# Recommender block: index work in the prologue, the features' copy, and the last step of the loop rearranged

### What does this kernel compute?

```python
def reference(dense, idx, W0, b0, W1, b1, W2, b2, tables, Wp, bp):
    # dense [2048, 13], idx [26, 2048], tables [26, 6250, 128], all float32 but idx (int32)
    h = relu(dense @ W0 + b0)                      # 13 -> 512
    h = relu(h @ W1 + b1)                          # 512 -> 256
    mlp = h @ W2 + b2                              # 256 -> 128
    emb = vmap(lambda tbl, i: tbl[i])(tables, idx) # an index past the end is clamped, a negative one wraps
    T = concatenate([mlp[:, None, :], transpose(emb, (1, 0, 2))], axis=1)   # [2048, 27, 128]
    Z = einsum('bnd,bmd->bnm', T, T)
    row, col = triu_indices(27, k=1)
    return concatenate([mlp, Z[:, row, col]], axis=1) @ Wp + bp             # [2048, 512]
```

### Which lines change?

Three things. (1) In the prologue the index operations with two SBUF operands become operations with one, the second operand being a scalar for each partition or a scratch tile in PSUM (the memory of `gram_ps`); `hot_row` is computed in three parts (step 0, steps 1 to 3, steps 4 to 7), and the first two `hot_set`s are made after the first part. (2) ScalarE writes `features` for the next step in the odd tile, after its third group, and not at the head of the step. (3) The loop runs over 7 steps, and the eighth is written out behind it without the `hot_set`s, `hot_rows` and features of a ninth.

```diff
--- before.py
+++ after.py
@@ -97,14 +97,14 @@
         table = sb("table", [P, PICKED])
         table_plus = sb("table_plus", [P, PICKED, TILES])
         row_idx = sb("row_idx", [P, PICKED, TILES], i32)
-        limits = sb("limits", [P, 3])
+        limits = sb("limits", [P, 4])
         near_clamped = sb("near_clamped", [1, STEPS, P])
         near_wrapped = sb("near_wrapped", [1, STEPS, P])
         near_start = sb("near_start", [1, STEPS, P], i32)
         cut_i = sb("cut_i", [P, CUTS], i32)
         cut_row = sb("cut_row", [P, CUTS])
         hot_raw = sb("hot_raw", [P, BATCH], i32)
-        hot_row = sb("hot_row", [P, STEPS + 1, SLOTS, P])
+        hot_row = sb("hot_row", [P, STEPS, SLOTS, P])
         hot_table = sb("hot_table", [CUT, CUTS, D])
         hot = sb("hot", [P, RING * SET, SLOTS * P])
         near_raw = hot[0:1, 0:BATCH // (SLOTS * P), :].rearrange("a r c -> a (r c)").bitcast(i32)
@@ -303,7 +303,7 @@
                         mm = pe.matmul(dst, w2_sb[:, k, :], h1[:, k, :], start=(k == 0), stop=(k == K1 - 1))
                 mm.then_inc(mlp_done, 1)
 
-            with pe.Fori(0, STEPS) as i:
+            def step(i, more):
 
                 for s in range(SLOTS):
                     for k in range(GROUPS):
@@ -312,7 +312,7 @@
                             mlp_block(i, k)
                             if k < SETS - AHEAD:
                                 hot_rows(i, (AHEAD + k) * SET, (AHEAD + k + 1) * SET)
-                        else:
+                        elif more:
 
                             hot_rows(i + 1, BESIDE * (k + 1), min(BESIDE * (k + 2), AHEAD * SET - 2))
                         pe.wait_ge(gathered[s][k], 16 * len(pool_tables(s, k)) * (i + 1))
@@ -339,17 +339,17 @@
                     pe.wait_ge(out_copied, SLOTS * i + s + 1)
                     pe.wait_ge(wp_loaded, 16 * (2 + len(WP_LOADS)))
                     pe.matmul(out_ps[:, :], vecT[s][:, :, 0], wp_mlp[:, :], start=True, stop=False)
-                    if s == 0:
+                    if s == 0 and more:
                         hot_rows(i + 1, 0, BESIDE - 1)
-                    else:
+                    elif more:
                         hot_rows(i + 1, AHEAD * SET - 2, AHEAD * SET - 1)
                     pe.wait_ge(packed, SLOTS * i + s + 1)
                     for c in range(CHUNKS):
                         mm = pe.transpose(pair_ps[0:PAIRS, c, :], pairs[:, c, :], ident[:, :])
                     mm.then_inc(pairs_done, 1)
-                    if s == 0:
+                    if s == 0 and more:
                         hot_rows(i + 1, BESIDE - 1, BESIDE)
-                    else:
+                    elif more:
                         hot_rows(i + 1, AHEAD * SET - 1, AHEAD * SET)
                     pe.wait_ge(ones_ready, 2)
                     pe.wait_ge(pairs_copied, SLOTS * i + s + 2)
@@ -358,6 +358,10 @@
                         mm = pe.matmul(out_ps[:, :], pairT[0:k, c, :], wp_pair[0:k, c, :],
                                        start=False, stop=(c == CHUNKS - 1))
                     mm.then_inc(projected, 1)
+
+            with pe.Fori(0, STEPS - 1) as i:
+                step(i, True)
+            step(STEPS - 1, False)
 
         @block.scalar
         def _(act):
@@ -384,6 +388,8 @@
                 act.wait_ge(denseT_done, h + 1)
                 act.activation(denseT[0:FEATURES, h * 4 * P:(h + 1) * 4 * P], dense_ps[h % 2][0:FEATURES, :],
                                ACT.Copy).then_inc(denseT_copied, 1)
+            act.wait_ge(denseT_copied, TILES // 4)
+            act.activation(features[:, :], denseT[:, 0:SLOTS * P], ACT.Copy).then_inc(features_ready, 1)
             act.wait_ge(mlp_loaded, MLP_LOADS * 16)
 
             def mlp_copy(i, c):
@@ -401,10 +407,7 @@
                         act.activation(vecT[s][:, :, 0], src[:, s * P:(s + 1) * P], ACT.Identity,
                                        bias=b2_sb[:, 0:1]).then_inc(mlp_copied, 1)
 
-            with act.Fori(0, STEPS) as i:
-                act.wait_ge(denseT_copied, TILES // 4)
-                act.activation(features[:, :], denseT[:, bass.ds(i * (SLOTS * P), SLOTS * P)], ACT.Copy)\
-                    .then_inc(features_ready, 1)
+            def step(i, more):
                 for s in range(SLOTS):
                     for k in range(GROUPS):
                         g = GROUPS * s + k
@@ -416,6 +419,9 @@
                             m = len(group_tables(k))
                             act.activation(vecT[s][:, :, 1 + GROUP * k:1 + GROUP * k + m].rearrange("d b n -> d n b"),
                                            trans_ps[1][:, 0:m, :], ACT.Copy).then_inc(copied_act, 1)
+                        if s == 1 and k == 2 and more:
+                            act.activation(features[:, :], denseT[:, bass.ds((i + 1) * (SLOTS * P), SLOTS * P)],
+                                           ACT.Copy).then_inc(features_ready, 1)
                         if s == 0 and k == SETS - AHEAD:
 
                             act.wait_ge(hot_used, SETS * (i + 1))
@@ -438,6 +444,10 @@
                     act.wait_ge(out_copied, SLOTS * i + s + 2)
                     act.dma_start(out_rows[bass.ds(SLOTS * i + s, 1), :, :].rearrange("a p n -> (a p) n"),
                                   out_sb[s][:, :]).then_inc(stored[s], 16)
+
+            with act.Fori(0, STEPS - 1) as i:
+                step(i, True)
+            step(STEPS - 1, False)
             for s in range(SLOTS):
                 act.wait_ge(stored[s], 16 * (STEPS + 1))
 
@@ -445,10 +455,9 @@
         def _(dve):
             for first in (copied_dve, turned, pairs_copied, near_free):
                 dve.sem_inc(first, 1)
-            dve.memset(limits[:, 0:1], 0.0).then_inc(limits_ready, 1)
-            dve.memset(limits[:, 1:2], float(VOCAB)).then_inc(limits_ready, 1)
-            dve.memset(limits[:, 2:3], float(-VOCAB)).then_inc(limits_ready, 1)
-            zero, wrap, floor = (limits[:, k:k + 1] for k in range(3))
+            for k, value in enumerate((VOCAB - 1, -VOCAB, 0, VOCAB)):
+                dve.memset(limits[:, k:k + 1], float(value)).then_inc(limits_ready, 1)
+            last_row, floor, zero, wrap = (limits[:, k:k + 1] for k in range(4))
             dve.wait_ge(table_i_ready, 1)
             dve.tensor_copy(table[:, :], table_i[:, :]).then_inc(table_ready, 1)
             dve.wait_ge(table_ready, 1)
@@ -469,42 +478,24 @@
             dve.memset(pairT[:, :, :], 1.0).then_inc(ones_ready, 1)
 
             near = near_raw.rearrange("a (p i s) -> a i p s", i=STEPS, s=SLOTS)[:, :, :, ROW_SLOT]
-            dve.wait_ge(limits_ready, 3)
+            dve.wait_ge(limits_ready, 4)
             dve.wait_ge(near_loaded, 16)
-            dve.scalar_tensor_tensor(out=near_clamped[:, :, :], in0=near, scalar=float(VOCAB - 1),
-                                     in1=floor[0:1, :].unsqueeze(2).to_broadcast([1, STEPS, P]),
-                                     op0=ALU.min, op1=ALU.max).then_inc(near_step, 1)
+            scratch = gram_ps[:, :, :].rearrange("p a b -> p (a b)")
+            under = scratch[0:1, 0:STEPS * P].rearrange("a (i p) -> a i p", i=STEPS)
+            dve.tensor_scalar(near_clamped[:, :, :], near, last_row[0:1, :], floor[0:1, :], ALU.min, ALU.max)\
+                .then_inc(near_step, 1)
             dve.wait_ge(near_step, 1)
-            dve.scalar_tensor_tensor(out=near_wrapped[:, :, :], in0=near_clamped[:, :, :], scalar=0.0,
-                                     in1=wrap[0:1, :].unsqueeze(2).to_broadcast([1, STEPS, P]),
-                                     op0=ALU.is_lt, op1=ALU.mult).then_inc(near_step, 1)
+            dve.tensor_scalar(under, near_clamped[:, :, :], zero[0:1, :], wrap[0:1, :], ALU.is_lt, ALU.mult)\
+                .then_inc(near_step, 1)
             dve.wait_ge(near_step, 2)
             dve.scalar_tensor_tensor(out=near_wrapped[:, :, :], in0=near_clamped[:, :, :], scalar=float(BY_ROW * VOCAB),
-                                     in1=near_wrapped[:, :, :], op0=ALU.add, op1=ALU.add).then_inc(near_step, 1)
+                                     in1=under, op0=ALU.add, op1=ALU.add).then_inc(near_step, 1)
             dve.wait_ge(near_step, 3)
-            dve.scalar_tensor_tensor(out=near_start[:, :, :], in0=near_wrapped[:, :, :], scalar=float(ROW_BYTES),
-                                     in1=zero[0:1, :].unsqueeze(2).to_broadcast([1, STEPS, P]),
-                                     op0=ALU.mult, op1=ALU.add).then_inc(near_step, 1)
+            dve.tensor_scalar(near_start[:, :, :], near_wrapped[:, :, :], zero[0:1, :], float(ROW_BYTES),
+                              ALU.add, ALU.mult).then_inc(near_step, 1)
 
             dve.wait_ge(cut_i_ready, 1)
             dve.tensor_copy(cut_row[:, :], cut_i[:, :]).then_inc(cut_ready, 1)
-            hot_flag = hot_raw[:, :].bitcast(fp32)
-            row = hot_row[:, 0:STEPS, :, :].rearrange("q i s p -> q p (i s)")
```

(48 more changed lines are left out.)

### Where does the old version spend its time?

The page is one execution under the profiler, slowest core; times in us unless marked ns, Lnnn a source line. Parts: engine busy times, 40 slices in busy tenths (PEclk is TensorE's granted clock), DMA queues, the critical chain, the costliest instruction groups (busy, mean ns, idle before and its releaser), DMA issues.

```text
span 527.9 us, 15823 instructions
## 1 busy us (share of the span) xinstructions
PE 443.8 (84%) x5778; PEld 329.9 (62%) x5778; DVE 233.8 (44%) x548; ACT 121.3 (23%) x197; POOL 381.5 (72%) x400
## 2 busy tenths in 40 slices
PE   4089988798988989798978989889896989889796
PEld 2077756476655857477664867557574776658573
DVE  6966425252444416252441525435162534425343
ACT  2001322122322223113321222123131133212231
POOL 6977777777777777777777777777777777777710
PEclk9579999999999999989997999989999999989999
DMA  9963343433334333433434334343344334343310
GB/s 210 251 111 56 55 70 63 74 53 54 73 53 73 54 55 71 74 55 53 73 55 71 55 53 75 52 73 58 51 75 71 56 51 73 55 74 56 51 35 20
DMA packets 23325, 36.83 MB, mean 70 GB/s; under 512 B 11824, under 2 KB 13744, under 8 KB 23183
## 3 DMA queue, kind: packets, MB, share of 16 engines
q0 software_dynamic: 12544, 25.72, 32.8%
q1 hardware_dynamic: 5492, 4.84, 4.0%
q10 hardware_dynamic: 5276, 6.13, 3.7%
HBM read 32.45 MB, written 4.19 MB: 69 GB/s over the span
## 4 chain that ended last, share of the span: by engine, by line
PE 74%; DVE 10%; ACT 7%; issue 6%; DMA 1%; ACTq 1%; SPq 0%; DVEq 0%
PE hot_ps L281 34%; PE gram_ps L336 12%; PE out_ps L358 9%; PE trans_ps L324 8%; PE mlp_ps L299 5%; PE mlp_ps L296 4%; DVE prod L545 3%; ACT pairs L433 2%; DVE pairT L547 2%; PE pair_ps L348 2%; ACT vecT L401 1%; ACT prod L426 1%; ACT out_sb L437 1%; DVE hot L513 1%; DMA raw_idx<-in_r_emb_indices_dram 1%
## 5 line engine op out<-in xcount | busy, mean ns | idle before, releaser
L255 POOL DMA_INDIRECT rows<-in_L_rec_emb_tables_dram,row_idx x392 | 380.6, 971 | 121.5 <-issue 118.7
L281 PE MATMUL hot_ps<-hot,hot_table 125*128 125x256 f32 x850 | 220.6, 399 | 16.4 <-DVE hot L513 16.2
L281 PEld LDWEIGHTS hot_ps<-hot,hot_table 125*128 125x128 f32 x850 | 159.7, 198 | 58.1 <-issue 34.9
L513 DVE TENSOR_SCALAR hot<-hot_row,cut_row 125x256 f32 (+1 forms) x435 | 134.5, 374 | 44.9 <-PE hot_ps L281 44.9
L529 DVE COPY vecT<-trans_ps 128x512 f32<-128x512 f32 (+1 forms) x56 | 59.5, 1063 | 137.2 <-PE trans_ps L324 137.2
L417 ACT ACTIVATE vecT<-trans_ps 128x512 f32<-128x512 f32 (+1 forms) x56 | 60.4, 1079 | 97.9 <-PE trans_ps L324 95.5
L336 PE MATMUL gram_ps<-vecT 128*27 128x27 f32 x4096 | 57.8, 194 | 23.6 <-ACT vecT L401 7.7
L336 PEld LDWEIGHTS gram_ps<-vecT 128*27 128x27 f32 x4096 | 47.6, 104 | 37.6 <-issue 18.8
L324 PE MATMUL trans_ps<-ident,rows 128*128 128x128 f32 x400 | 63.5, 277 | 0.0
L324 PEld LDWEIGHTS trans_ps<-ident,rows 128*128 128x128 f32 x400 | 51.8, 144 | 10.8 <-issue 0.8
L358 PE MATMUL out_ps<-wp_pair,pairT 117*128 117x512 f32 (+1 forms) x96 | 47.2, 629 | 3.5 <-DVE pairT L547 3.5
(11 more groups left out here) (44 smaller groups left out, 120.9 us busy)
## 6 DMA issues: line engine op xcount, KB each, us to landing
rows<-in_L_rec_emb_tables_dram SPq DMA_DIRECT2D x1024, 0.5 KB
rows<-in_L_rec_emb_tables_dram,row_idx POOLq DMA_INDIRECT x392, 3.4
out_dram<-out_sb ACTq DMA_DIRECT2D x16, 256.0 KB, 2.6
hot_table<-in_L_rec_emb_tables_dram SPq DMA_DIRECT2D x5, 560.0 KB
hot_raw<-in_r_emb_indices_dram ACTq DMA_DIRECT2D x1, 1024.0 KB, 9.2
w_sb<-in_L_rec_W_dram ACTq DMA_DIRECT2D x1, 512.0 KB
wp_pair<-in_L_rec_Wp_dram SPq DMA_DIRECT2D x14, 26.0 KB
hot_table<-in_L_rec_emb_tables_dram SPq DMA_DIRECT2D x5, 65.0 KB
```

Of the source, the lines that this page charges most:

```text
L255: pool.indirect_dma_start(out=rows[s][:, n, :], out_offset=None, in_=table_rows, in_offset=bass.IndirectOffsetOnAxis(ap=row_idx[:, n, t:t ...
L281: mm = pe.matmul(hot_ps[:, 0:SLOTS * P], hot_table[:, c, :], hot[0:CUT, c % (RING * SET), :], start=(c == 0), stop=(c == CUTS - 1))
L513: made = dve.tensor_scalar(hot[0:CUT, (q % RING) * SET + k, :], hot_row[0:CUT, bass.ds(i, 1), :, :].rearrange("q i s p -> q (i s p)"), cut ...
```

### How long did it take before?

| what | value |
|---|---|
| median time of 3 runs | 531.36 us (528.87 to 533.26) |
| the profiled execution's own time | 529.67 us |
| its span | 527.9 us |
| TensorE matmuls, busy | 443.8 us (84%) |
| VectorE, busy | 233.8 us (44%) |
| ScalarE, busy | 121.3 us (23%) |
| GpSimd, busy | 381.5 us (72%) |
| chain that ended last | TensorE 74%, VectorE 10%, ScalarE 7%, issue 6% |
| SyncE's issues of single rows | 1024, from 35.37 us on, for 467.92 us |

### What was expected?

GpSimd's gathers were to bound the kernel: last gather 492.0 + 3.4 landing + 0.8 transpose and copy + 12.1 tail = 508.3 us span. With the 1.8 to 3.5 us by which times exceed the span, 511 us, range 507 to 518.

### Did it help?

The edit saved 2.8% of the run time.

The changed kernel takes 515.83 us (median of 4 runs, 515.40 to 517.87) beside 531.38 us before: ratio 0.9718, 95% interval 0.967 to 0.9766, 15.6 us less. The profiled execution took 517.87 us with a span of 515.8; the other three took about 2 us less.

A forecast was written before the change was run, and what follows sets the result against it.

The forecast's parts named there:

- GpSimd would set the end: End of kernel: the last gather near 492.0 us sets a span of 508.3 us; TensorE alone would end at 506.8.
- the features leave the chain and 14.6 us of waits go: TensorE at L296: writing features in the odd tile removes 14.6 us of waits; the write at 467.73 leaves the chain.
- one-source operations give the gathers back: GpSimd's gathers, nearly all in the prologue: index operations with one SBUF source return about 10.5 us; last gather near 492.
- that term: Gathers' busy time: 380.6 us against 392 x 0.944 = 370.0, so about 10.5 us lost and to be returned.
- the earlier first product brings only 0.5 us: TensorE's start: earlier hot rows worth up to 8 us, counted 0.5 because the first odd tile needs 128 single rows.
- dropping the products is worth 6 us to TensorE: TensorE's last tiles: about 8.8 us of next products dropped in tile 15, copies give back some 3: gain 6.
- its strongest way to the other side: Gathers held as before and the straight last step stopping for instructions several times: about 529 us; chance within 1% 0.04.
- The tail of 12.1 us: From the start of the gram products to the end: 12.1 us, taken from the kernel before.

### Why the prediction held, and where its steps missed

The prediction was 511 us in a range of 507 to 518; measured were 515.83 us, from 531.38.

**The main cause.** Two chains of nearly equal length ran side by side, TensorE's work and GpSimd's gathers, and the change shortened both. The copy of the features in the odd tile takes the wait at the head of each step off TensorE's chain (14.6 us in all); alone in the old kernel it brings 531.0 to 521.4 us, where the gathers stop it. The shorter index work lets the gathers end 8.3 us earlier (last one at 494.28 us, not 502.56); together with the copy, in the looped kernel, that gives 512.9 us, 16.8 less than the 529.75 us of the kernel before on the same chip. The last step written out gives 2 to 3 us back, to 515.8. Each of the first two parts is needed: with the features back at the head the kernel took 531.5 us (no gain), with the old index work 524.7 us. Both still had the last step written out; the new index work alone, in the looped kernel, was not run.

**That GpSimd would set the end: right.** The chain of the changed kernel is gathers from 311.75 us up to 493 us, and TensorE waits for them at the transposes.

**That the features leave the chain and 14.6 us of waits go: right.** The waits at that line are 0.0 after.

**That one-source operations give the gathers back: the gain came, the reason was wrong, and that it came is in part luck, as the same edit also made the operations short.** I put the loss down to two SBUF sources. With two sources in the new short parts the last gather started only 0.5 us later. With two sources and all 2048 rows in one operation it started at 498.65 us, 4.4 us later than in the changed kernel. With one source and the clamp as one operation of 2.00 us, one gather took 2.62 us. What counts among these index operations is how long one lasts whose operands all lie in SBUF, since a gather that meets it early waits for its end; those with an operand in PSUM blocked none. As a rule for all operations in SBUF it does not hold: a MEMSET of 1.76 us lay over a whole gather of 0.94. The new order of dimensions helps too: two of the three whole-batch operations took 2.29 us in it, against 3.60 and 3.83. The Trainium skill, page "SBUF — State Buffer", section "SBUF: two separate sides", says that VectorE and GpSimd share a pair of ports that one of them locks for a whole instruction, VectorE when it runs in a 2-port mode or, against a GpSimd operation that reads SBUF, when it has two SBUF inputs. The trace agrees on the whole instruction: gathers ended 0.7 to 0.8 us after the operation. By this page one SBUF source is no protection where the operation runs in a 2-port mode; whether the 2.00 us clamp did, no trace here shows.

**The size of that term: 10.5 us forecast, 8.3 measured.** I took the excess over 0.944 us for every gather as gone; 2.2 us of it stayed (372.2 - 370.0), 1.7 of it in six gathers of 1.05 to 1.52 us in the prologue. The operations that form the gathers' own row numbers still have two SBUF sources, and two of these gathers lie beside them.

**That the earlier first product brings only 0.5 us: right in kind.** TensorE waits 4.8 us in the first odd tile for single rows. With the features at the head, so that TensorE alone set the end, the first MLP product came 8.5 us earlier than in the kernel before (32.84 us, not 41.33), and the first one of the second step 0.4 us later (102.74, not 102.36): the wait for the single rows, 5.6 us there, and what followed took all of it.

**That dropping the products is worth 6 us to TensorE and nothing is lost by it: wrong.** Where TensorE did set the end, with the features at the head, the stretch from tile 14's last transpose to the end took 38.0 us without the products, 36.7 with them in the kernel before. Where the gathers set it, the products fit into the wait for the gathers: with them back, tile 15's gram products start at 498.89 us, without them at 499.04. The step written out is code that runs once, and TensorE pauses in it, 1.66 us in the gram products of tile 15. With the products kept in the straight code the pause (2.20 us) and the time (516.2 us) stay, and with the loop over all 8 steps both go (512.9 us). The prediction had this mechanism as its strongest way to the other side, and left it out of its sum. The page of the profile counts 11 instruction transfers in the changed kernel and 6 both before and in the looped one, and one lies 2.8 us before TensorE goes on after the pause (499.8 and 502.60 us); that it waits for instructions fits this and is not shown beyond it. The Trainium skill, page "Runtime: NRT & Kernel Launch", section "Instruction fetch mechanics", calls the crossing from one block of instructions to the next mostly hidden and says that kernels prefer full unrolling where possible. Here the measurement differs, and decides: TensorE pauses 1.66 us in the last step's straight code, and the kernel is 2 to 3 us longer than the looped one.

**The tail of 12.1 us: it was 16.8.** Forecast span 508.3, measured 515.8. The difference of 7.5 us is 2.3 from the gathers (494.28, not 492.0), 0.6 between the last gather and the gram products (4.8, not 4.2) and 4.7 from the tail. Besides the pause of 1.66 us it is the granted clock: 0.60 of full speed over the tail, so between the two levels of 2.4 and 1.2 GHz and mostly at the lower, where the output products take 4.39 us and not 2.85. TensorE had been idle for 7.65 of the 13 us before (busy 5.35 from 486 to 499). But the clock had fallen earlier: it was 0.50 from 482 to 487 us, after a pause of 1.51 us in tile 14's gram products and with no products of a next step among the others. With the products kept in the straight code it was 0.89 in the tail. With the looped step it was 1.00 and the tail 12.1 us. The other runs of the changed kernel had a higher mean clock (0.963 to 0.969, the profiled one 0.946) and took about 2 us less, so the profiled tail is probably the longest of the four; they left no trace that shows it.

### What carries over to other kernels?

Where two engines run side by side with nearly the same total, look for the smaller term of both before pricing one: the copy of the features alone was worth 9.6 us here, and with the new index work beside it 16.8. Where GpSimd issues back to back, keep each VectorE operation with all operands in SBUF no longer than about one gather, or put an operand in PSUM; making the sources one is not enough where the operation stays long. Do not write a last step out to save work that fits in a wait: TensorE then paused in the code that runs once, and here that cost 2 to 3 us.

### What was not expected of the hardware?

A gather blocked by a VectorE operation ended 0.7 to 0.8 us after the operation's end, or 0.1 after it if it was met late (the gather at 7.81 us of the changed kernel took 1.52 us and ended at 9.33, the operation at 9.20); so beside two-source operations of 0.42 to 1.89 us the longest gather took 1.72 us, 0.8 more than alone, and most took no more than 1.2. An operation with one SBUF tensor as its source, the 2.00 us clamp from int32 to float32, blocked a gather for its whole length. And the gathers landed faster in the changed kernel, 2.5 us in the median against 3.4, which I can't explain from these runs: with the step looped it was 2.6 and with the products kept 2.5, but 3.4 again with only the clamp made one long operation.
